# Graph attention on one core: the adjacency turned by transposing DMAs instead of TensorE, masks in pairs of columns, and a re-spaced row normalisation

## The chip, the cores and the metric

The kernel runs on one core of a Trainium2 chip. The metric is the device time of one execution in microseconds, as the median over runs. Times inside an execution come from the profile of one execution. Engines are TensorE (PE, its weight loads are listed apart as PEld), VectorE (DVE), ScalarE (ACT), GpSimd (POOL) and SyncE (SP), which only issues DMAs here.

## What is computed

One graph attention layer with 8 heads over 6144 nodes, a residual and a layer norm. `x` is 6144 x 512 in float32, `adj` is 6144 x 6144 in int32.

```
h = einsum('ni,hif->hnf', x, W)                 # 8 heads, 64 features each
s1 = einsum('hnf,hf->hn', h, a1);  s2 = einsum('hnf,hf->hn', h, a2)
scores = leaky_relu(s1[:, :, None] + s2[:, None, :], 0.2)
att = softmax(where(adj > 0, scores, -9e15), axis=-1)
out = elu(einsum('hnm,hmf->hnf', att, h) as 6144 x 512)
return layernorm(x + out)
```

## The kernel before

The exponential of a leaky relu of a sum is one of two products, depending on the sign of s1 + s2. So for each node pair the kernel needs two bits only: is there an edge, and is the sum positive. For each head it makes two tables V (positive and negative side, 65 columns each with a high and a low half, 130 in all, float16), and each output is a sum of 0/1 masks times V. TensorE does these sums. The mask is the stationary operand (128x128 fp8), V the moving one.

**Loops.** Rows i are cut into 6 blocks of 1024 (`NB`, `IBT` = 8 tiles of 128). For each block come the 8 heads, 48 "heads" in all, numbered n = 8 b + h. A head has 6 segments s of 8 column tiles c each (`SEG`), numbered q = 6 n + s. A segment is 128 matmuls, a head 768 (`accumulate`, L1184).

**Masks.** ScalarE makes tiles 0 to 5 of a segment (`compare`, L536, `ACT_TILES`) and VectorE tiles 6 and 7 (L825, `DVE_TILES`), as bytes in one of four buffers. VectorE then forms the positive mask by an AND with the adjacency bytes (`take_positive`, L838) and the negative one by an XOR (`take_negative`, L846). TensorE waits for `pos_done` and `neg_done`. After a head ScalarE copies the low parts of the sums (`low_parts`, L620) and VectorE joins the high ones (`join`, L879); TensorE's next head waits for that (`evac_a`, `evac_b`).

**Adjacency.** The masks need adjacency transposed: j on the partitions, i along them. `adj` is handled in 24 units of 256 columns per block, 144 in all. SyncE loads a unit (`load_unit`, 1 MB), VectorE turns it into bytes (`cast_unit`, L733), TensorE turns it by 16 small matmuls with a packing matrix `mpack` that puts four rows' bytes into one word (`turn_unit`, L1094), and ScalarE casts the result (`evac_unit`, L527 for the first block, L532 later). The first block's 24 units are made in the prologue and stay in `adjt`. Those of block b + 1 are made during block b, three per head, stored to DRAM (`store_unit`, L431, 256 KB each) and read back four at a time when the old block's segment is no longer needed (`reload`, L438, during the last head of a block and the first of the next).

**The prologue.** In its first part TensorE turns the 48 x tiles (L1105) and computes the scores s1 and s2 (L1115), which are turned back by L1125. In its second part it projects x to h (L1157) while ScalarE and VectorE build V, which goes to DRAM (`v_scratch`). V of the next head is reloaded during each head (L390).

**Order.** All order is written out by hand. Each engine runs its own program; SyncE issues all these DMAs in one order, and a wait of one DMA holds up those behind it. The rows of the first five blocks are normalised during later heads. `LN_AT` says at which segment number q a row tile's sum and statistics are taken (VectorE, `take_rows`); GpSimd then computes the inverse root, ScalarE normalises (`normalise_rows`, L645), and SyncE stores.

## Time and profile before

| | us |
|---|---|
| median of 3 runs (2460.55 to 2465.24) | 2463.09 |
| profiled execution, its own time | 2461.44 |
| its span, first to last instruction | 2459.3 |
| prologue, up to the first aggregation matmul | about 291.6 |
| one head, while adjacency is prepared | 44.90 |

The span is the time between the first and the last instruction; 2.1 us lie around it. Up to 291.6 us the prologue runs, then come 48 heads; units of adjacency are turned in the first 40 of them. The last 20 us are the last head's tail.

### The profile page before, as it was taken

The page shows a single profiled execution, that of the slowest core. Times are in us where ns is not written, and L with a number is a line of the kernel's source. Part 1 is how long each engine was busy: PE and PEld are TensorE (multiplying, and loading weights), DVE is VectorE, ACT ScalarE, POOL GpSimd, SP SyncE. Part 2 cuts the span into 40 slices and gives each one's busy share as a digit, 9 for nine tenths or more (in the row PEclk, how much of TensorE's full clock was granted, in tenths as well). Part 3 has the DMA queues.
Part 4 walks back from the last instruction along what each step waited for, and adds up shares of the span by engine and source line. Part 5 has one row for each costly group of instructions (what it writes and reads, how often), then busy time and mean ns, then how long its engine had stood idle before and what let it go on. Part 6 is the DMA issues. An engine that isn't in the chain of part 4 may idle for free.

```text
span 2459.3 us, 88294 instructions
## 1 busy us (share of the span) xinstructions
PE 2410.1 (98%) x39896; PEld 2270.1 (92%) x39896; DVE 2275.7 (93%) x2181; ACT 2180.9 (89%) x2649; POOL 718.9 (29%) x695
## 2 busy tenths in 40 slices
PE   7999999999999999999999999999999999999996
PEld 3444699999999999999999999999999999999996
DVE  5577899999999999999999999999999999999897
ACT  3398898989989999999999999999999999999895
POOL 0000000000022352443533534435335244253552
PEclk9999999999999999999999999999999999999998
DMA  8488855545756557765567665567655656423221
GB/s 259 155 254 270 289 182 173 192 157 203 264 170 216 196 186 251 252 207 198 169 217 258 223 216 191 193 211 255 234 187 180 215 196 241 172 75 144 89 89 45
DMA packets 308426, 484.20 MB, mean 197 GB/s; under 512 B 56904, under 2 KB 228936, under 8 KB 289608
## 3 DMA queue, kind: packets, MB, share of 16 engines
q1 hardware_dynamic: 303600, 476.95, 56.9%
q8 instruction: 315, 5.16, 0.9%
q10 hardware_dynamic: 4448, 1.57, 0.3%
q14 instruction: 63, 0.52, 0.1%
HBM read 398.20 MB, written 80.28 MB: 195 GB/s over the span
## 4 chain that ended last, share of the span: by engine, by line
PE 91%; DVE 3%; ACT 2%; DMA 1%; issue 1%; POOL 1%; ACTq 0%; SPq 0%; DVEq 0%; POOLq 0%
PE ps L1184 83%; PE ps L1157 4%; PE ps L1094 2%; PE ps L1115 2%; ACT shared L536 1%; DMA adj_in<-in_adj_dram 0%; ACT z L583 0%; DMA shared<-in_L_gnn_W_dram 0%; PE ps L1105 0%; DMA v_scratch<-shared 0%; DVE shared L838 0%; ACTq L548 0%; ACT shared L583 0%; DVE shared L814 0%; DVE shared L825 0%
## 5 line engine op out<-in xcount | busy, mean ns | idle before, releaser
L1184 PE MATMUL ps<-shared 128*128 128x130 f16 x36864 | 2122.5, 220 | 4.6 <-DVE z L879 4.6
L1184 PEld LDWEIGHTS ps<-shared 128*128 128x128 fp8e4 x36864 | 2103.6, 97 | 4.9 <-DVE shared L838 4.5
L536 ACT ACTIVATE shared<-z,n 128x1024 int8<-128x1024 f32 x864 | 916.1, 1139 | 0.0
L536 ACT ACTIVATE shared<-s1b,n 128x1024 int8<-128x1024 f32 x852 | 904.0, 1140 | 6.6 <-DMA v_scratch<-shared 6.6
L838 DVE TENSOR_TENSOR shared<-shared,adjt 128x2048 int32<-128x2048 int32 x288 | 657.5, 2283 | 59.6 <-ACT shared L536 59.6
L846 DVE TENSOR_TENSOR shared<-shared,adjt 128x2048 int32<-128x2048 int32 x288 | 656.9, 2281 | 3.9 <-PE ps L1184 3.9
L1287 POOL TENSOR_SCALAR lt<-lmv 128x1 f32<-128x1 f32 x40 | 99.3, 2484 | 1552.3 <-DVE lmv L928 1552.3
L825 DVE TENSOR_SCALAR shared<-s1b,sc 128x1024 int8<-128x1024 f32 x300 | 210.9, 743 | 0.0
L825 DVE TENSOR_SCALAR shared<-z,sc 128x1024 int8<-128x1024 f32 x288 | 202.7, 745 | 0.0
L733 DVE TENSOR_SCALAR adj_f<-adj_in 128x2048 uint8<-128x2048 int32 x144 | 175.6, 1219 | 25.8 <-DMA adj_in<-in_adj_dram 25.8
L620 ACT ACTIVATE z<-ps 128x585 f32<-128x585 f32 x96 | 63.2, 659 | 143.5 <-PE ps L1184 143.5
L1157 PE MATMUL ps<-shared 128*128 128x512 f32 x384 | 169.3, 596 | 1.1 <-ACT z L583 1.1
L1295 POOL TENSOR_TENSOR lt<-lt 128x1 f32<-128x1 f32 x120 | 163.8, 1365 | 9.4
L1157 PEld LDWEIGHTS ps<-shared 128*128 128x128 f32 x384 | 71.5, 190 | 85.3 <-issue 83.2
L1297 POOL TENSOR_SCALAR lt<-lt 128x1 f32<-128x1 f32 x120 | 133.4, 1111 | 10.5
L1299 POOL TENSOR_TENSOR lscale<-lscale,lt 128x1 f32<-128x1 f32 x120 | 117.7, 981 | 10.0
L1293 POOL TENSOR_TENSOR lt<-lscale 128x1 f32<-128x1 f32 x120 | 95.8, 798 | 9.6
L879 DVE TENSOR_TENSOR z<-ps,z 128x585 f32<-128x585 f32 x96 | 72.8, 759 | 17.6 <-ACT z L620 17.4
L1094 PEld LDWEIGHTS ps<-mpack,adj_f 128*128 128x128 fp8e4 x2304 | 73.3, 96 | 16.0 <-issue 8.9
L1094 PE MATMUL ps<-mpack,adj_f 128*128 128x32 bf16 x2304 | 79.9, 176 | 5.7 <-DVE adj_f L733 5.5
L532 ACT CAST z<-ps 128x512 int32<-128x512 f32 x120 | 68.2, 568 | 0.0
L890 DVE TENSOR_TENSOR z<-z,ac 128x1040 f32<-128x1040 f32 (+1 forms) x49 | 59.4, 1211 | 0.1
(116 smaller groups left out, 886.6 us busy)
## 6 DMA issues: line engine op xcount, KB each, us to landing
shared<-v_scratch SPq DMA_DIRECT2D x144, 1040.0 KB, 8.8
adj_in<-in_adj_dram SPq DMA_DIRECT2D x144, 1024.0 KB, 6.8
adjt_scratch<-z SPq DMA_DIRECT2D x120, 256.0 KB, 6.8
adjt<-adjt_scratch SPq DMA_DIRECT2D x30, 1024.0 KB, 10.4
v_scratch<-z SPq DMA_DIRECT2D x12, 1040.0 KB, 6.4
z<-in_x_dram SPq DMA_DIRECT2D x48, 256.0 KB, 5.6
s1b<-negs_scratch SPq DMA_DIRECT2D x24, 512.0 KB, 6.4
z<-negs_scratch SPq DMA_DIRECT2D x24, 512.0 KB, 6.5
```

The lines of the kernel that those rows point to most:

```text
L536: return act.activation(cmp_i8[(n * NSEG + s) % 4][:, c * IB:(c + 1) * IB], s1b[n % 2], ACT.Sign, bias=n2[:, h, s * SEG + c:s * SEG + c + 1])
L733: dve.tensor_scalar(adj_f8[:, :, :], adj_in[:, g % 2], 0.0, float(ONE_F8), ALU.is_gt, ALU.mult).then_inc(adj_cast, 1)
L825: i = dve.tensor_scalar(cmp_i8[q % 4][:, c * IB:(c + 1) * IB], s1b[n % 2], sc[:, NH + h, s * SEG + c:s * SEG + c + 1], -1.0, ALU.is_lt, AL ...
L838: dve.tensor_tensor(cmp32[q % 4], cmp32[q % 4], adjt32[:, s * SW:(s + 1) * SW], ALU.bitwise_and).then_inc(pos_done, 1)
L846: dve.tensor_tensor(neg32[s % 2], cmp32[q % 4], adjt32[:, s * SW:(s + 1) * SW], ALU.bitwise_xor).then_inc(neg_done, 1)
L1094: i = pe.matmul(ps[:, 6 + parity, at:at + 32], f8[:, t, c * P:(c + 1) * P], mpack[:, :], start=True, stop=True)
L1157: i = pe.matmul(ps[:, 2 + t % 4], xT[:, t, c], Wsb[:, c], start=(c == 0), stop=(c == KC - 1))
L1184: return pe.matmul(ps[:, r // PER_BANK, at:at + REG], m[:, c * IB + t * P:c * IB + (t + 1) * P], V[hp][:, s * SEG + c, sg], start=first, s ...
L1287: pool.tensor_scalar(v, lmv[:, 1:2], EPS, None, ALU.add).then_inc(ln_step, 1)
L1295: pool.tensor_tensor(rr, rr, half, ALU.mult).then_inc(ln_step, 1)
L1297: pool.tensor_scalar(rr, rr, 1.5, None, ALU.add).then_inc(ln_step, 1)
L1299: pool.tensor_tensor(r, r, rr, ALU.mult).then_inc(ln_step, 1)
```

## The change

- The cast bytes are stored as they are, row i after row i, 256 bytes per row and unit (`store_unit` from two buffers of `adj_f8`), for all six blocks, the first too (144 stores in place of 120). They are read back by a transposing DMA on 16-bit elements, one per unit (`turn_unit` is now SyncE's), straight into `adjt`, 144 of them. TensorE's 2304 small matmuls, ScalarE's 144 casts, `mpack` and its scale are gone.
- Since a 16-bit element holds two neighbouring j, partition p of a unit holds j = 2 p and 2 p + 1, with their bytes alternating along i. Masks are written in that layout, with a step of two bytes, and the matmul reads its weights with that step. x tiles are loaded as even and odd rows (`x_pairs`) to match. The scores are turned twice, in each of both orders (12 x 4 more small transposes on TensorE).
- ScalarE takes seven mask tiles in place of six in segments 0 and 4, and VectorE one in place of two.
- In the prologue the unit's cast comes every four x tiles, beginning at tile 11, and SyncE issues per step: load of unit k + 2, store of k, transpose of k - 1. A cast waits for the store of two units before; a transpose waits for its store.
- The last 9 row tiles in place of 6 are spaced 4.6 segments apart, a row is normalised 5 segments after it is taken (4 before, for the last), and none is left behind the loop.

```diff
-ACT_TILES = (0, 1, 2, 3, 4, 5)
-DVE_TILES = (6, 7)
+ACT_TILES = ((0, 1, 2, 3, 4, 5, 6), (0, 1, 2, 3, 4, 5), (0, 1, 2, 3, 4, 5), (0, 1, 2, 3, 4, 5),
+             (0, 1, 2, 3, 4, 5, 6), (0, 1, 2, 3, 4, 5))
+DVE_TILES = ((7,), (6, 7), (6, 7), (6, 7), (7,), (6, 7))
...
-    adjt_d = nc.dram_tensor("adjt_scratch", [(NB - 1) * UNITS, P, 2 * IB], U8, kind="Internal").ap()
+    a8_d = nc.dram_tensor("adj8_scratch", [NB * UNITS, IB, 2 * P], U8, kind="Internal").ap()
...
+        def pairs(area):
+            return area.rearrange("p (q i e) -> p q e i", q=SEG // 2, e=2)
...
+        a8_rows = a8_d.rearrange("u (t p) j -> u p t j", p=P)
...
-        LAST_EVEN = EARLIER - 6
+        LAST_EVEN = EARLIER - 9
         LN_AT = [(i + NH + 1) * NSEG + 4 for i in range(LAST_EVEN + 1)]
-        LN_AT += [LN_AT[LAST_EVEN] + 23 * k // 5 for k in range(1, 6)]
-        LN_LOAD = {q - 4: i for i, q in enumerate(LN_AT)}
+        LN_AT += [LN_AT[LAST_EVEN] + 23 * k // 5 for k in range(1, 9)]
+        LN_LOAD = {q - 3: i for i, q in enumerate(LN_AT)}
         LN_TAKE = {q: i for i, q in enumerate(LN_AT)}
-        LN_NORM = {q + (5 if i < LAST_EVEN else 4): i for i, q in enumerate(LN_AT)}
+        LN_NORM = {q + 5: i for i, q in enumerate(LN_AT)}
...
+            def store_unit(g):
+                sp.wait_ge(adj_cast, g + 1)
+                sp.dma_start(a8_rows[g], adj_f8[:, g % 2]).then_inc(adj_stored[g % 2], 16)
+
+            def turn_unit(g):
+                b, k = g // UNITS, g % UNITS
+                for e in range(2):
+                    sp.wait_ge(adj_stored[e], (g + 2 - e) // 2 * 16)
+                sp.dma_start_transpose(adjt16[:, k * IB:(k + 1) * IB], a8_d[g].bitcast(U16)
+                                       ).then_inc(adjt_loaded[k // 4], 16)
...
             def reload(b, s):
                 sp.wait_ge(neg_done, ((b - 1) * NH + NH - 1) * NSEG + s + 1)
...
+                for g in range(b * UNITS + 4 * s, b * UNITS + 4 * s + 4):
+                    turn_unit(g)
...
-                return act.activation(cmp_i8[(n * NSEG + s) % 4][:, c * IB:(c + 1) * IB], s1b[n % 2], ACT.Sign,
+                return act.activation(cmp_i8[(n * NSEG + s) % 4][:, c // 2, c % 2], s1b[n % 2], ACT.Sign,
...
             def cast_unit(g):
                 dve.wait_ge(adj_loaded[g % 2], (g // 2 + 1) * 16)
-                if g:
-                    dve.wait_ge(adj_turned, g)
+                if g >= 2:
+                    dve.wait_ge(adj_stored[g % 2], g // 2 * 16)
...
-                        return pe.matmul(ps[:, r // PER_BANK, at:at + REG], m[:, c * IB + t * P:c * IB + (t + 1) * P],
+                        return pe.matmul(ps[:, r // PER_BANK, at:at + REG], m[:, c // 2, c % 2, t * P:(t + 1) * P],
...
-                    g = UNITS + n * UPH + s // 2
-                    if s % 2 == 0 and g < NB * UNITS:
-                        turn_unit(g, g % 2)
```

ScalarE's program of one head in the middle, before. L536 is a mask tile, L532 the cast of a turned unit, L620 the low parts, L645 a normalised row, L629 and L631 belong to the head's elu:

```order
L536 ACTIVATE shared<-s1b,n 128x1024 x2
L532 CAST z<-ps 128x512
L536 ACTIVATE shared<-s1b,n 128x1024 x10
L620 ACTIVATE z<-ps 128x585
L536 ACTIVATE shared<-s1b,n 128x1024 x2
L620 ACTIVATE z<-ps 128x585
L536 ACTIVATE shared<-s1b,n 128x1024 x2
L532 CAST z<-ps 128x512
L536 ACTIVATE shared<-s1b,n 128x1024 x5
L645 ACTIVATE shared<-shared,lshift,lscale 128x512
L536 ACTIVATE shared<-s1b,n 128x1024 x5
L532 CAST z<-ps 128x512
```

The same place after (L535 is the mask tile, L610 the low parts, L635 the row):

```order
L535 ACTIVATE shared<-s1b,n 128x1024 x13
L610 ACTIVATE z<-ps 128x585
L535 ACTIVATE shared<-s1b,n 128x1024 x2
L610 ACTIVATE z<-ps 128x585
L535 ACTIVATE shared<-s1b,n 128x1024 x7
L635 ACTIVATE shared<-shared,lshift,lscale 128x512
L535 ACTIVATE shared<-s1b,n 128x1024 x13
```

The three casts are gone from the head, and 13 mask tiles stand where 12 did, once in segments 0 and 1 and once in segments 3 and 4. The two low-part copies still have two mask tiles between them.

SyncE's program at a block's end before, where the last head of block 0 goes over into the first of block 1. L390 loads V, L363 a unit of adjacency, L431 stores a turned unit, L438 reads four back:

```order
L363 DMA adj_in<-in_adj_dram 128x8x256
L431 DMA adjt_scratch<-z 128x2048
L438 DMA adjt<-adjt_scratch 128x4x2048 x2
L390 DMA shared<-v_scratch 128x4160
L363 DMA adj_in<-in_adj_dram 128x8x256
L431 DMA adjt_scratch<-z 128x2048
L438 DMA adjt<-adjt_scratch 128x4x2048 x2
L390 DMA shared<-v_scratch 128x4160
L363 DMA adj_in<-in_adj_dram 128x8x256
L431 DMA adjt_scratch<-z 128x2048
L438 DMA adjt<-adjt_scratch 128x4x2048
```

The same place after (L359 loads a unit, L370 stores its bytes, L376 transposes one unit, L414 loads V):

```order
L359 DMA adj_in<-in_adj_dram 128x8x256
L370 DMA adj_scratch<-adj_f 128x8x256
L376 DMA_TRANSPOSE adjt<-adj_scratch 128x1024 x8
L414 DMA shared<-v_scratch 128x4160
L359 DMA adj_in<-in_adj_dram 128x8x256
L370 DMA adj_scratch<-adj_f 128x8x256
L376 DMA_TRANSPOSE adjt<-adj_scratch 128x1024 x8
L414 DMA shared<-v_scratch 128x4160
L359 DMA adj_in<-in_adj_dram 128x8x256
L370 DMA adj_scratch<-adj_f 128x8x256
L376 DMA_TRANSPOSE adjt<-adj_scratch 128x1024 x4
```

Each reload of four units has become four transposes in the same place of the queue, and the stores stand where they stood.

## Rows read from the trace of the kernel before

**Rows 1.** The page, part 1: busy time of each engine, share of the span, instructions.

```profile
PE 2410.1 (98%) x39896; PEld 2270.1 (92%) x39896; DVE 2275.7 (93%) x2181; ACT 2180.9 (89%) x2649; POOL 718.9 (29%) x695
```

**Rows 2.** Head windows: length; PE, PEld, DVE, ACT, POOL busy (count); clock, DMA share, GB/s.

```profile
847.93:892.83 44.90, 44.90 (x819) 44.90 (x818) 43.98 (x39) 42.03 (x44) 17.74 (x17) 1.00 0.58 192
982.63:1027.53 44.90, 44.90 (x819) 44.90 (x818) 43.97 (x39) 42.03 (x44) 17.47 (x17) 1.00 0.84 286
```

**Rows 3.** The chain that ended last, pieces: start us, us, what.

```profile
354.03 14.52 PE ps L1184 x256
368.55 0.39 PE ps L1094 x16
368.94 14.68 PE ps L1184 x256
...
2075.14 182.16 PE ps L1184 x3200
2305.38 46.42 PE ps L1184 x768
```

**Rows 4.** Waits, between 291 and 2075, then of the whole span: total, times, longest.

```profile
ACT z L620 <- PE ps L1184: 119.1, 78, 4.4
...
ACT shared L645 <- POOL lshift L1303: 20.1, 3, 10.2
...
PE ps L1184 <- DVE z L879: 4.6, 2, 4.4
```

**Rows 5.** The window of the prologue, columns as in rows 2.

```profile
0.00:291.60 291.60, 266.73 (x1259) 127.22 (x1259) 202.49 (x373) 192.36 (x576) 1.94 (x14) 0.99 0.77 238
```

**Rows 6.** A window of 50 us around TensorE's longest pause, columns as in rows 2.

```profile
2260.00:2310.00 50.00, 45.60 (x765) 45.46 (x763) 43.10 (x39) 43.99 (x45) 18.39 (x17) 0.94 0.33 120
```

**Rows 7.** Groups by line and shape: count | busy us, mean ns of one | idle before.

```profile
L536 ACT ACTIVATE shared<-s1b,n 128x1024 int8<-128x1024 f32 x852 | 904.0, 1140 | 6.6 <-DMA v_scratch<-shared 6.6
L532 ACT CAST z<-ps 128x512 int32<-128x512 f32 x120 | 68.2, 568 | 0.0
L825 DVE TENSOR_SCALAR shared<-z,sc 128x1024 int8<-128x1024 f32 x288 | 202.7, 745 | 0.0
```

**Rows 8.** Groups by line of VectorE between 109 and 118 us.

```profile
L781 DVE TENSOR_SCALAR z<-z 128x384 f16<-128x384 f32 x2 | 1.9, 1126 | 0.0
...
L778 DVE TENSOR_SCALAR z<-z 128x384 f32<-128x384 f32 x2 | 0.6, 351 | 0.0
```

**Rows 9.** DMA: queue 1 of the span, issues, and queue 10 from 0 to 20 us.

```profile
q1 hardware_dynamic: 303600, 476.95, 56.9%
...
adjt_scratch<-z SPq DMA_DIRECT2D x120, 256.0 KB, 6.8
adjt<-adjt_scratch SPq DMA_DIRECT2D x30, 1024.0 KB, 10.4
...
q10 hardware_dynamic: 4448, 1.57, 40.3%
```

**Rows 10.** The chain in the prologue, pieces.

```profile
48.93 0.34 PE ps L1125 x4
...
50.49 0.49 ACT adjt L527
```

**Rows 11.** SyncE's waits from 291 to 2075; SyncE's timeline; VectorE's cast in the timeline.

```profile
SPq L363 <- DVE adj_f L733: 842.6, 78, 13.5
...
964.41 2.66 SPq L438 DMA_DIRECT2D adjt<-adjt_scratch  x2
...
976.42 0.37 SPq L363 DMA_DIRECT2D adj_in<-in_adj_dram  x1
...
977.53 2.78 SPq L438 DMA_DIRECT2D adjt<-adjt_scratch  x2
...
993.82 0.37 SPq L438 DMA_DIRECT2D adjt<-adjt_scratch  x1
...
1004.02 1.21 DVE L733 TENSOR_SCALAR adj_f<-adj_in 128x2048 uint8<-128x2048 int32 x1
```

More of the change, by code:

```diff
@@ L146, in bass_gat @@
         dtab = z[:, 15488:15488 + NT * NH * 8].bitcast(F16).rearrange("p (t h s l) -> p t h s l", t=NT, h=NH, s=2)
-        u_, t2_, t3_, s1r = (zf(1536 * k, NH * NT) for k in range(4))
+        u_, t2_, t3_ = (zf(1536 * k, NH * NT) for k in range(3))
         t1_ = zf(8320, NH * NT)
@@ L151, in bass_gat @@
         s1b = [s1b0[:, :], zf(0, IB)]
-        adj_st = [z[:, 4096 + 2048 * k:6144 + 2048 * k] for k in range(2)]
         raw = zf(8192, 18 * D1).rearrange("p (r f) -> p r f", f=D1)
@@ L369, in load_x, with step @@
                     sp.wait_ge(x_normed, t - XR + 1)
-                sp.dma_start(xs[:, t % XR], x_r[t]).then_inc(x_loaded[t % XR], 16)
+                sp.dma_start(xs[:, t % XR], x_pairs[t // 2, t % 2]).then_inc(x_loaded[t % XR], 16)
+            def store_unit(g):
[7 more added lines that the diff above has]
+                                       ).then_inc(adjt_loaded[k // 4], 16)
+            def step(k):
+                load_unit(k + 2)
+                store_unit(k)
+                if k == 7:
+                    sp.wait_ge(wn_ready, 1)
+                if k == 11:
+                    sp.wait_ge(x_normed, NT)
+                if k == UNITS // 2 + 1:
+                    sp.wait_ge(sc_ready, 4)
+                if k == O_TOP // (2 * IB) + 1:
+                    for e in range(2):
+                        sp.wait_ge(v_stored[e], MOVED // 4 * 16)
+                    sp.wait_ge(lo_made, 2 * MOVED)
+                if k:
+                    turn_unit(k - 1)
             for t in range(NT):
@@ L400, in _ @@
                 if k is not None:
-                    load_unit(k + 2)
+                    step(k)
                 if t % (2 * SEG) == 2 * SEG - 1:
@@ L459, in _ @@
                         load_y()
+                    if s == NSEG - 1 and 0 < n <= EARLIER:
+                        store_elu(n - 1)
                     if n * NSEG + s in LN_STORE:
@@ L472, in _ @@
                         reload(b, NSEG - 1)
-                    if s == NSEG - 1 and 0 < n <= EARLIER:
-                        store_elu(n - 1)
-            for q in range(NQ, NQ + 6):
-                if q in LN_STORE:
-                    store_rows(LN_STORE[q])
             by_act = by_dve = 0
@@ L593, in _ @@
                 h_tile(t)
-                k = late_unit(t)
-                if k is not None:
-                    if k == O_TOP // (2 * IB):
-                        for e in range(2):
-                            act.wait_ge(v_stored[e], MOVED // 4 * 16)
-                        act.wait_ge(lo_made, 2 * MOVED)
-                    evac_unit(k)
                 for q in range(MADE):
@@ L674, in _ @@
                         low_parts(n - 1, 0)
-            for q in range(NQ, NQ + 6):
-                if q in LN_NORM:
-                    normalise_rows(LN_NORM[q])
             low_parts(NHEADS - 1, 0)
@@ L815, in low_halves, with compare @@
                                              vhf[g], ALU.mult, ALU.add).then_inc(lo_made, 1)
-            def compare(n, s, tiles=DVE_TILES, last=True):
+            def compare(n, s, tiles=None, last=True):
                 h = n % NH
@@ L1084, in _ @@
         def _(pe):
-            def turn_unit(g, parity):
-                pe.wait_ge(adj_cast, g + 1)
-                if g >= 2:
-                    pe.wait_ge(adj_evac, g - 1)
-                f8 = adj_f8[:, :, :].bitcast(F8)
-                for c in range(2):
-                    for t in range(IBT):
-                        at = c * 256 + t * 32
-                        i = pe.matmul(ps[:, 6 + parity, at:at + 32], f8[:, t, c * P:(c + 1) * P], mpack[:, :],
-                                      start=True, stop=True)
-                i.then_inc(adj_turned, 1)
             pe.wait_ge(ident_made, 1)
@@ L1232, in path @@
                 pe.wait_ge(g_h_made, NT * 2)
-                n2_ = sc[:, NH:2 * NH, :].rearrange("p h t -> p (h t)")
-                for c in range(NH * NT // P):
-                    i = pe.transpose(ps[:, 0, c * P:(c + 1) * P], n2_[:, c * P:(c + 1) * P], id32[:, :])
-                i.then_inc(g_s2_turned, 1)
-                pe.wait_ge(g_s2_copied, 1)
+                pe.wait_ge(pool_made, 2)
                 with pe.Fori(0, NT * NH) as n:
```

138 lines of the change are left out of this document (39 added, 99 removed).

## The prediction

> **What bounds the kernel now.** I read the page first. TensorE is busy for 98% of the span, VectorE for 93%, ScalarE for 89% [rows 1]. Such shares are means, so I went on to the windows, one head of 44.90 us at a time [rows 2]. In the forty heads that still prepare adjacency TensorE never pauses (44.90 of 44.90 at clock 1.00), while VectorE has 43.97 and ScalarE 42.03 to do. So TensorE sets the pace, VectorE is 0.9 us behind it and ScalarE 2.9. The chain says the same in pieces: 256 aggregation matmuls in 14.52 to 14.68 us, then 16 turning matmuls in 0.39 us, in strict alternation [rows 3]. Three such insertions per head are 1.18 us. The late heads without them confirm it: 3200 matmuls in 182.16 us are 56.9 ns each, 43.72 us for the 768 of a head, and 44.90 - 43.72 = 1.18. ScalarE's largest wait in this stretch, 119.1 us, is for TensorE's sums [rows 4]: that is slack, not a limit.
>
> The first 291.6 us are another stage. TensorE is busy 266.73 us of it, but the DMA engines are busy for 0.77 of it, 224.5 us [rows 5]. That stage has two limits near each other. Near the end, one interruption stands out: TensorE waits 4.4 us at one place (4.6 in all) for the sums to be taken away, behind ScalarE, which had waited up to 10.2 us for GpSimd's row statistics [rows 4]. The granted clock is 0.94 over the 50 us around it, and the next 768 matmuls take 46.42 us instead of 43.72 [rows 3, 6].
>
> **The change part by part.** *TensorE in the heads.* 120 units of 16 matmuls go, 40 heads x 1.18 us = 47.2 us. Nothing is queued in their place. The gain counts in full only if VectorE and ScalarE finish a head in 43.72 us.
>
> *ScalarE per head.* It loses three casts of 0.568 us (1.70) and gains two compares, 38 in place of 36. Busy time over count is 904.0/852 = 1.06 us each, so +2.12 [rows 7]. 42.03 - 1.70 + 2.12 = 42.45 us, 97.1% of 43.72. *VectorE per head.* It loses two compares at 202.7/288 = 0.70 us [rows 7]: 43.97 - 1.41 = 42.56 us, 97.3% of 43.72. It runs today at 97.9% of its head without making TensorE wait, so I take both engines to fit. ScalarE is the less sure one. Its slack shrinks from 2.9 to 1.3 us, and it must be at hand when a head ends to copy the low parts; two compares stand between the two copies, before and after. I charge 3 us in the whole run for this.
>
> *Masks with a byte step of two.* Compares now write every second byte, and the weight loads read every second byte. The trace has no such access. The nearest rows are writes with a large step: 384 two-byte values scattered 64 bytes apart take 1126 ns, against 351 ns for the same instruction with dense output [rows 8]. So the bounds are nothing and a factor of 3.2. A step of two bytes is much nearer to dense, so I take nothing. The Trainium skill, "SBUF — State Buffer" (its note on SBUF cachelines), explains where such a cost begins: accesses stay at full rate while at least two fall into one 16-byte line, which a step of 64 bytes breaks and a step of two does not. By that rule the price here is nothing as well; rows and rule agree on the scattered write. For the weight loads, the turning pairs bound a dense load from above: 0.39 us/16 = 24 ns [rows 3]. If a strided load took twice that it would still hide behind a 56.9 ns matmul; at four times (98 ns) it would not.
>
> *DMA work.* In all this S and X are the time for which one unit (256 KB) occupies all 16 engines, for the new store and for the transposing read. A plain price comes from the page: queue 1 moved 476.95 MB in 56.9% of 2459.3 us, 2.93 us per MB, 0.77 us a unit. The new store goes in rows of 256 bytes, 1024 per unit. Small packets are seen at the start: 4448 packets filled 40.3% of 16 engines for 20 us, 29 ns each, which is 1.86 us for 1024 [rows 9]. So S lies between 0.77 and 1.86; I take 1.3. No transposing DMA is in the trace. Below, X can't be under the 0.77 of a plain read. Above, if every two-byte element became a packet at 29 ns, it would be 131072 x 29/16 ns = 237 us. It reads 256-byte rows as the store writes them, so I take the store's neighbourhood, X = 1.5. This is the choice on which the forecast rests.
>
> *The first stage.* TensorE and ScalarE save: 15 units between the projection tiles at 0.39 us (5.9), and in eight early rounds 0.39 + 0.49 us of turning and cast, less 0.34 for the doubled transposes of the scores [rows 10], 4.3; together some 10 us, to 281.6. But DMA work grows to 224.5 + 24 x (1.3 + 1.5) = 291.7 us. The stage can't be shorter than its DMA work, so I expect no gain here: it stays at 291.6. At X = 0.77 it would give most of the 10 us.
>
> *The block transitions.* Before, five of six 1 MB reloads are issued between 964.41 and 993.82; a pair takes SyncE up to 2.78 us [rows 11], behind transfers already queued. Now 24 transposes take their places, 8 + 8 + 4 + 4. An ordinary head has the engines at 0.58, one with reloads in it at 0.84 [rows 2], so 0.42 is free for the transposes. By the third group, 29 us after the first, 16 X is queued and 12 us of it are worked off. What suffers first is the adjacency load behind them: one issued at 976.42 is cast at 1004.02 [rows 11], 27.6 us later, and it needs 3 us itself. So up to 16 X - 12 = 24.6, X = 2.3, nothing waits; at X = 1.5 the backlog is 12 us. V has a whole head of cover. SyncE's own queue: its 842.6 us of waiting for casts in 1783 us [rows 11] covers 24 issues even at 1.4 us each. The new wait of the cast for the store of two units before has the same cover. Where this cover is gone, VectorE's cast stands in front of the next compare, the masks come late, and TensorE stops.
>
> *Last rows spread.* Rows are now normalised five segments after they are taken, which gives GpSimd's chain one segment of 7.3 us more; ScalarE waited 10.2 us at worst. I expect the interruption to go: 4.6 us plus 46.42 - 43.72 = 2.7 us, together 7.3.
>
> **Sum.** 2461.44 (the profiled execution's time) - 47.2 - 7.3 + 3 + 0 = 2409.9. The median of the runs is 1.65 us above the profiled execution, so 2412.
>
> **The rivals.** (a) *Forecast*, X up to about 2: 2393 to 2435. Chance 0.66.
> (b) *ScalarE becomes the bound* and gives a part back. If copying the low parts costs it a forced wait of 2 us per head, a head takes 44.45 us and 40 heads lose 29 us: about 2440. For it: a slack of 1.3 us. Against it: VectorE lives with 0.9. Chance 0.06.
> (c) *The transposes are somewhat slow*, X = 2 to 2.6: the first stage grows by 24 us per us of X, and from 2.3 on each transition by 20. At 2.6, a quarter of the 10.4 us in which a reload of four units lands [rows 9], the first stage is 318 us (+26) and the five transitions cost 30: 2412 + 26 + 30 = 2468. The gain is gone at X = 2.55 (+25, +25, 2462), the point from which it decides. Chance 0.06.
> (d) *The transposes are slow*: each occupies the engines as long as a 256 KB store takes to land today, X = 6.8 [rows 9]. First stage 224.5 + 24 x 8.1 = 419 (+127), transitions 5 x 20 x 4.5 = 450: about 2990, slower. Chance 0.17. The Trainium skill has rules on both sides. "VectorE: DVE Perf Modes" (The three transpose paths) gives a DMA transpose of 128x128 two-byte values 1309 ns; a unit is eight of them, by estimate 10.5 us if they follow each other, slower still than this rival. "DMA: Bandwidth & Descriptors" (Rules for kernel authors) gives 261 GB/s, by estimate 1.0 us a unit, the first-stage gain too. No row here decides between them.
> (e) *Strided bytes cost*: if ScalarE's compares took 10% longer, 38 x 0.11 = 4 us per head, 46.5 us instead of 43.72, 48 x 2.8 = 134 us: 2546. Chance 0.05.
>
> **Numbers.** Under 0.2% (5 us) two runs of this kernel can't be told apart. Faster: all of (a), (b) and some two thirds of (c), 0.76. Same: 0.02. Slower: 0.22. The range starts at 2392 and has to leave out most of (d) above; it ends at 2530, with little under 0.2 left out. The likeliest case's own range is 2393 to 2435.
>
> **What would show it.** Right: heads of 43.7 us with TensorE at full share; VectorE and ScalarE at 42.5; the compares at 1.06 and 0.70 us and 56.9 ns a matmul, unchanged; a first stage of about 292 us with DMA near 1; no wait of VectorE's cast for its load at the transitions; no gap in TensorE after 2000 us. Wrong: waits of the cast or of the first masks of a block for DMAs every eighth head (c, d), with transposes that land after more than some 10 us; longer compares or weight loads (e); a TensorE that waits for VectorE's join at each head (b); gaps in TensorE also bring the clock down, as they did here once.

## The result: slower by 0.9%, and the profile after

| | before | after |
|---|---|---|
| median of the runs (us) | 2461.82 (2459.61 to 2465.24) | 2483.14 (2481.56 to 2483.57) |
| span of the profiled execution (us) | 2459.3 | 2481.4 |

The ratio is 1.0086, 95% interval 1.007 to 1.0102. Forecast were 2412 us and faster. The page after, parts 1 and 3, which answers [rows 1, 9]:

```profile
PE 2372.0 (96%) x37640; PEld 2223.0 (90%) x37640; DVE 2224.9 (90%) x2086; ACT 2211.5 (89%) x2600; POOL 716.7 (29%) x688
...
q1 hardware_dynamic: 572320, 489.75, 68.1%
```

No engine is busier in share than TensorE, and TensorE's share fell from 98 to 96%: something makes it wait. The windows (length; PE, PEld, DVE, ACT, POOL busy; clock, DMA share, GB/s) show where. A head in the middle, in answer to [rows 2], then the first stage in three stretches, then a transition between blocks in two:

```profile
850.00:893.70 43.70, 43.70 (x771) 43.70 (x769) 42.84 (x37) 42.71 (x44) 17.57 (x17) 1.00 0.62 201
...
0.00:100.00 100.00, 72.13 (x314) 35.25 (x315) 54.92 (x123) 33.70 (x56) 0.43 (x6) 0.93 0.98 273
100.00:140.00 40.00, 38.49 (x124) 15.86 (x123) 15.57 (x29) 12.87 (x40) 0.43 (x1) 1.00 0.26 57
140.00:300.00 160.00, 148.27 (x335) 62.96 (x334) 119.20 (x199) 122.44 (x418) 0.00 (x0) 0.99 1.05 284
990.00:1050.00 60.00, 60.00 (x1059) 60.00 (x1057) 56.44 (x49) 58.98 (x61) 17.56 (x17) 1.00 1.08 236
1050.00:1065.00 15.00, 8.35 (x148) 8.17 (x145) 7.17 (x7) 12.01 (x12) 5.36 (x3) 0.89 1.09 258
```

An ordinary head takes 43.70 us with TensorE busy all of it. The loss is in two other places. In the first 100 us the DMA engines stand at 0.98 and TensorE has 72.13 us of work done. (The share adds up the time that packets took, and can pass 1.00.) At the end of each block they stand at 1.08 for 60 us, and then TensorE stops for almost half of 15 us. TensorE's timeline (start, length, matmuls, idle before) gives the first three of those stops (the other two are 9.10 and 2.06 us), the start of aggregation ahead of them, and the last matmuls:

```profile
302.16 5.67 PE L1140 MATMUL ps<-shared 128*128 128x130 f16 x96
...
359.58 10.62 PE L1140 MATMUL ps<-shared 128*128 128x130 f16 x183 [2.81 <-DVE z L856]
...
706.46 9.11 PE L1140 MATMUL ps<-shared 128*128 128x130 f16 x128 [4.35 <-DVE shared L823]
...
1065.76 8.85 PE L1140 MATMUL ps<-shared 128*128 128x130 f16 x128 [7.41 <-DVE shared L823]
...
1424.27 3.92 PE L1140 MATMUL ps<-shared 128*128 128x130 f16 x43 [6.66 <-DVE shared L823]
...
2374.28 87.59 PE L1140 MATMUL ps<-shared 128*128 128x130 f16 x1536 [1.32 <-DVE z L856]
```

The row at 359.58 is the second head's first matmul. Before, the first 128 aggregation matmuls began at 280.53, and not at the 291.6 of the table of times, where the first head's second segment begins; the turning at 323.49 followed the 640th matmul, and 128 more from 323.89 bring the second head to about 331.2. The last 1536 matmuls before ran from 2352.03 for 87.56 us. A stop also costs clock: the 128 matmuls behind the one of 7.41 us take 8.85 us, and 7.50 behind the one of 2.06, and the granted clock from 1050 to 1065 is 0.89.

**Where 22 us came from.** To the end of the first head +28.4 (331.2 to 359.6). From there to the end of the last aggregation matmul it is 2108.4 us before (to 2439.6) and 2102.3 after (to 2461.9). At 43.72 us a head, 47 heads are 2054.8, so before lost 53.6 there (39 heads of turning, 46, and the interruption near 2300, 7), after 47.5, of which 46 lie around the five transitions. The tail is 0.2 shorter. 28.4 - 53.6 + 47.5 - 0.2 = 22.1, the difference of the spans. So the gain of the forecast is there, and two new losses of 28 and 46 us took its place.

**What TensorE waits for.** The waits (total, times, longest), in answer to [rows 4]:

```profile
DVE shared L898 <- DMA shared<-elu_scratch: 38.8, 4, 12.1
...
PE ps L1140 <- DVE shared L823: 31.7, 7, 9.1
...
DVE shared L815 <- DMA adjt<-adj_scratch: 8.9, 1, 8.9
```

At four of the five transitions VectorE waits for a row of the normalisation (`elu_scratch`, L898) that SyncE loaded late, and the masks (L815, L823) are queued behind it. At the first, where no rows are normalised yet, it waits 8.9 us for the masks' adjacency. SyncE's timeline (start, length, DMA) over the second transition shows why it was late, and the row of L376 the least, median and longest issue of the 144 transposing reads:

```profile
1002.47 0.43 SPq L359 DMA_DIRECT2D adj_in<-in_adj_dram  x1
...
1003.63 17.34 SPq L376 DMA_TRANSPOSE adjt<-adj_scratch  x8
...
1022.12 0.43 SPq L359 DMA_DIRECT2D adj_in<-in_adj_dram  x1
...
1025.10 11.04 SPq L376 DMA_TRANSPOSE adjt<-adj_scratch  x4
...
1042.69 11.13 SPq L376 DMA_TRANSPOSE adjt<-adj_scratch  x4
...
1054.49 0.42 SPq L448 DMA_DIRECT2D shared<-elu_scratch  x1
```

```profile
L376 SPq DMA_TRANSPOSE adjt<-adj_scratch x144: 1159/1258/8506, 41.8 to 2131.9; - x144
```

Before, two reads of 1 MB took SyncE 2.78 us [rows 11]. Now eight transposing ones take it 17.34. Most take 1.25 us, but the first behind an adjacency load takes 5 to 8.5. In the first stage every round has such a one. The round at 47 us, then how long its one load (L359) took to land:

```profile
47.17 1.93 SPq L366 DMA_DIRECT2D z<-in_x_dram  x4
49.15 0.42 SPq L359 DMA_DIRECT2D adj_in<-in_adj_dram  x1
...
50.71 6.65 SPq L376 DMA_TRANSPOSE adjt<-adj_scratch  x1
57.46 0.53 SPq L366 DMA_DIRECT2D z<-in_x_dram  x1
```

```profile
DMA to landing us min/median/max: 8.4/8.4/8.4
```

The load issued at 49.15 lands at 57.55, and the transposing read leaves SyncE at 57.36, 0.2 us earlier. The load issued at 1022.12 lands 10.1 us later, at 1032.2; the first read of the group at 1025.10 leaves at 1032.1. The same holds for all 22 such reads of the first stage: each leaves SyncE 0.1 to 0.2 us before the load ahead of it lands. While SyncE is held, the next x tiles aren't asked for, nor is the next store; and the cast of a unit waits for the store of two units before. VectorE's wait for that store between 0 and 330 us:

```profile
DVE adj_f L717 <- DMA adj_scratch<-adj_f: 31.3, 12, 5.8
```

Of these 31.3 us 25.5 lie in the first 100.

### The profile page after: what moved, and what is told of

It reads as the page before. It is cut to its first block, busy times and chain, and to the rows that moved or that the text cites. A ratio compares the mean times of both kernels' runs of the same rounds, so it can differ in the third digit from the quotient of the medians.

```text
span 2481.4 us, 83612 instructions
## 1 busy us (share of the span) xinstructions
PE 2372.0 (96%) x37640; PEld 2223.0 (90%) x37640; DVE 2224.9 (90%) x2086; ACT 2211.5 (89%) x2600; POOL 716.7 (29%) x688
## 3 DMA queue, kind: packets, MB, share of 16 engines
q1 hardware_dynamic: 572320, 489.75, 68.1%
## 4 chain that ended last, share of the span: by engine, by line
PE 48%; ACT 3%; DVE 3%; DMA 2%; issue 1%; SPq 1%; POOL 1%; DVEq 0%; ACTq 0%; POOLq 0%
PE ps L1140 48%; ACT shared L535 3%; DMA adj_scratch<-adj_f 1%; SPq L376 1%; DVE shared L815 1%; DVE shared L823 0%; DMA shared<-elu_scratch 0%; POOL lscale L1238 0%; DVE shared L804 0%; DVE z L856 0%; ACT adj_in L630 0%; POOL lshift L1242 0%; DVE adj_f L717 0%; POOL lt L1226 0%; DVE lstats L900 0%
## 5 line engine op out<-in xcount | busy, mean ns | idle before, releaser
L535 ACT ACTIVATE shared<-z,n 128x1024 int8<-128x1024 f32 x912 | 960.7, 1145 | 0.0
L535 ACT ACTIVATE shared<-s1b,n 128x1024 int8<-128x1024 f32 x899 | 947.3, 1145 | 9.4 <-DMA v_scratch<-shared 9.4
L815 DVE TENSOR_TENSOR shared<-shared,adjt 128x2048 int32<-128x2048 int32 x288 | 659.2, 2289 | 76.9 <-ACT shared L535 64.7
L823 DVE TENSOR_TENSOR shared<-shared,adjt 128x2048 int32<-128x2048 int32 x288 | 658.2, 2285 | 4.2 <-PE ps L1140 3.8
L717 DVE TENSOR_SCALAR adj_f<-adj_in 128x2048 uint8<-128x2048 int32 x144 | 175.8, 1221 | 31.3 <-DMA adj_scratch<-adj_f 31.3
L804 DVE TENSOR_SCALAR shared<-s1b,sc 128x1024 int8<-128x1024 f32 x253 | 180.7, 750 | 0.0
L804 DVE TENSOR_SCALAR shared<-z,sc 128x1024 int8<-128x1024 f32 x240 | 171.6, 751 | 0.0
L610 ACT ACTIVATE z<-ps 128x585 f32<-128x585 f32 x96 | 63.3, 660 | 106.2 <-PE ps L1140 106.2
L1232 POOL TENSOR_TENSOR lt<-lscale 128x1 f32<-128x1 f32 x120 | 128.7, 1072 | 9.6
L1234 POOL TENSOR_TENSOR lt<-lt 128x1 f32<-128x1 f32 x120 | 119.2, 993 | 9.4
L1236 POOL TENSOR_SCALAR lt<-lt 128x1 f32<-128x1 f32 x120 | 99.5, 829 | 10.5
L898 DVE TENSOR_TENSOR shared<-shared 128x512 f32<-128x512 f32 x40 | 27.5, 687 | 38.8 <-DMA shared<-elu_scratch 38.8
L1229 POOL TENSOR_SCALAR lscale<-lt 128x1 int32<-128x1 int32 x40 | 57.1, 1428 | 3.2
L1066 PE MATMUL ps<-id,z 128*128 128x128 f32 x192 | 31.5, 305 | 25.7 <-DMA z<-in_x_dram 17.9
```

The lines of the kernel that those rows point to most:

```text
L535: return act.activation(cmp_i8[(n * NSEG + s) % 4][:, c // 2, c % 2], s1b[n % 2], ACT.Sign, bias=n2[:, h, s * SEG + c:s * SEG + c + 1])
L717: dve.tensor_scalar(adj_f8[:, g % 2], adj_in[:, g % 2], 0.0, float(ONE_F8), ALU.is_gt, ALU.mult).then_inc(adj_cast, 1)
L804: i = dve.tensor_scalar(cmp_i8[q % 4][:, c // 2, c % 2], s1b[n % 2], sc[:, NH + h, s * SEG + c:s * SEG + c + 1], -1.0, ALU.is_lt, ALU.mult)
L815: dve.tensor_tensor(cmp32[q % 4], cmp32[q % 4], adjt32[:, s * SW:(s + 1) * SW], ALU.bitwise_and).then_inc(pos_done, 1)
L823: dve.tensor_tensor(neg32[s % 2], cmp32[q % 4], adjt32[:, s * SW:(s + 1) * SW], ALU.bitwise_xor).then_inc(neg_done, 1)
L1232: pool.tensor_tensor(rr, r, r, ALU.mult).then_inc(ln_step, 1)
```

## The experiments

The first batch asked what holds the transitions, and what each part is worth.

**Rows loaded earlier.**

```
-        LN_LOAD = {q - 3: i for i, q in enumerate(LN_AT)}
+        LN_LOAD = {q - (4 if i <= LAST_EVEN else 3): i for i, q in enumerate(LN_AT)}
```

> The changed kernel with one number back: the x and elu rows for the row normalisation are loaded four segments ahead instead of three (three only for the last rows), so that in the first head of a block they stand ahead of the four transposes of the last segment in SyncE's order. Theory A (order in SyncE's queue): VectorE's 38.8 us of waiting for the row loads in four block transitions go, TensorE's pauses there with them, about 2483 - 30 = 2453 us. Theory B (the 16 DMA engines are full for some 75 us at a transition, whatever comes first): the row loads stop being waited for but V, adjacency or the masks' adjacency come late in their place, 2475 to 2483 us.

Measured: 2471.38 us, ratio to before 1.0041 (1.0029 to 1.0052). VectorE's waits between 300 and 2160 us:

```profile
DVE shared L815 <- DMA adjt<-adj_scratch: 37.5, 5, 9.7
DVE shared L898 <- DMA shared<-elu_scratch: 2.5, 2, 2.2
```

The wait for the row is gone (38.8 to 2.5), and the one for the masks' adjacency stands in its place (8.9 to 37.5, once per transition). It gives 12 us at the median; its ten runs spread from 2464.62 to 2479.66. So it is theory B's mechanism, with a little more gain than it allowed. The row was the last to arrive, and not by much: all of that queue was late.

**All transposing reads as plain ones, in long rows.**

```
-                sp.dma_start_transpose(adjt16[:, k * IB:(k + 1) * IB], a8_d[g].bitcast(U16)
+                sp.dma_start(adjt[:, k * 2 * IB:(k + 1) * 2 * IB], a8_d[g].rearrange("(p t) j -> p (t j)", p=P)
...
```

> The changed kernel with every transposing read replaced by a plain read of the same 256 KB in 2048-byte rows, which leaves the adjacency unturned (the output is of a scrambled graph; the work is the same). The stores, the masks' byte step and the order stay. If the price is in the transposing reads (about 1.6 us of all DMA engines and 1.25 us of SyncE's issue each, against 0.77 and 0.4): prologue 20 us shorter, four of five transition pauses gone, about 2435 us. If the price is in the new stores in 256-byte rows and in the prologue's new waits between cast, store and load: no more than 10 us less, 2473 us or above.

Measured: 2410.21 us, ratio 0.9788 (0.9772 to 0.9805). Aggregation begins at 276.8, and one piece of the chain is

```profile
331.80 1748.70 PE ps L1140 x30720
```

that is, 40 heads of 43.72 us with no pause. Whatever costs 73 us, it hangs on these reads; the masks, the split and the rows don't slow these heads. The gain is 25 us more than was expected from the prices of engine time and issue.

**The same in the first block alone.** The edit stands under `if g < UNITS:`.

> As the run before, but plain reads only for the first block's 24 units, in the prologue (its adjacency stays unturned); the other 120 are transposed. If the prologue's 22 us come from the transposing reads' share of full DMA engines: aggregation starts 15 to 20 us earlier than in the changed kernel and the transitions stay, 2463 to 2468 us. If they come from the stores and waits: 2478 to 2483.

Measured: 2452.48 us, ratio 0.9962 (0.9946 to 0.9977), 31 us less than the change and better than both expectations; aggregation begins at 281.5, 21 us sooner. The seven runs spread from 2446.68 to 2459.45, so the 31 is good to some 5 us.

**The same in the later blocks alone.** The edit stands under `if g >= UNITS:`.

> Edit: the changed kernel with the transposing reads of the later blocks (120 units) put in place by plain reads of 2048-byte rows; the 24 of the first block stay transposing. The later blocks' bytes are then not turned and the numbers differ. If the pauses at the transitions and the longer first stage are two separate losses, this one should win back the transitions alone: 2483 less the 73 us of the run with all reads plain plus the 31 us of the run with the first block's plain, 2440. First stage stays at 302 us. If they were coupled (a late prologue shifting the row loads), it would be under 2430 or over 2455.

Measured: 2439.85 us, ratio 0.9916 (0.9903 to 0.993), 43 us less. The pauses are gone and aggregation begins at 302.5. 31 + 43 = 74 against the 73 of both together: two separate losses that add up, as expected, within the spread of the run before.

**Plain reads in rows of 256 bytes.** The same bytes in the transposing read's row length, without transposing.

```
+                sp.dma_start(adjt[:, k * 2 * IB:(k + 1) * 2 * IB].rearrange("p (t j) -> p t j", t=IBT),
+                             a8_rows[g]).then_inc(adjt_loaded[k // 4], 16)
```

> The changed kernel with every transposing read replaced by a plain read in 256-byte rows, the transposing read's own row length (the adjacency stays unturned, the output is of a scrambled graph). If the short rows are the price: nearer to the changed kernel, 2450 us or more. If it is the transposing itself, by issue or by engine time: near the plain reads in long rows, 2410 to 2420 us.

Measured: 2434.46 us, ratio 0.9888 (0.9871 to 0.9904). The time lies between both expectations, and each is right in one place. Aggregation begins at 300.2, as late as with transposing reads, and at the five transitions some 7 us are lost in place of 46 (in the profiled run, the slowest of the four). So short rows alone bring the first stage's loss, and at the transitions it is the transposing. SyncE's timeline shows no such clear divide. At 50 us a round takes 9.8 us here too: the read holds SyncE for 4.2 us in place of 6.7, but the four x tiles behind it take 3.9 in place of 1.9. And in the second transition eight plain short reads hold it for 15.2 us against 17.3. Plain DMAs are held as well, then, and a small difference in the hold goes with a large one in the pauses.

**The row schedule alone, on the kernel before.** `LAST_EVEN`, the rows' spacing, `LN_NORM` and `LN_STORE` as in the change, the store of the elu ahead of the row loads, rows loaded four segments ahead.

> The kernel before with the new row schedule alone (nine last rows 4.6 segments apart, normalised five segments after they are taken, none behind the loop, the elu store ahead of the row loads). If the one interruption of TensorE near 2300 us goes as forecast (4.6 us of pause and 2.7 us of slower matmuls): 2461.8 - 7.3 = 2454.5 us. If ScalarE's wait only moves: 2460 to 2463.

Measured: 2452.14 us, ratio 0.9962 (0.9948 to 0.9977), 9 us less. The window of [rows 6]:

```profile
2260.00:2310.00 50.00, 50.00 (x883) 50.00 (x881) 48.23 (x43) 46.89 (x49) 25.32 (x22) 1.00 0.38 137
```

TensorE has 50.00 in place of 45.60 and the clock is 1.00 in place of 0.94: the interruption is gone.

**The old split of the mask tiles, in the change.**

```
+ACT_TILES = ((0, 1, 2, 3, 4, 5),) * 6
+DVE_TILES = ((6, 7),) * 6
```

> The changed kernel with the mask tiles divided as before, six for ScalarE and two for VectorE in every segment. VectorE then has 43.97 us of work per head against TensorE's 43.74: if VectorE becomes the bound, 40 x 0.25 = 10 us more, 2493 us, and the transitions recover more slowly. If its slack was not needed: 2483 us.

Measured: 2498.57 us, ratio 1.0148 (1.0131 to 1.0165), 15 us more than the change where 10 were expected. A head in the middle:

```profile
850.00:893.70 43.70, 43.48 (x764) 43.34 (x762) 43.60 (x38) 40.22 (x42) 17.53 (x17) 1.00 0.62 202
```

VectorE has 43.60 of 43.70 and TensorE no longer 43.70: the new split was needed.

**x tiles issued by ScalarE**, to free SyncE of them in the first stage (the `dma_start` of tiles 8 and on moves behind ScalarE's copy of the tile).

> The changed kernel with the loads of x tiles 8 to 47 issued by ScalarE, behind its copy of the tile whose place they take, in place of SyncE. Theory Q (SyncE's queue is held by the transposing DMAs, 9.6 us per round of four tiles where a round took 6.85): x is no longer late, the first part of the prologue gets up to 15 us shorter, about 2470 us. Theory D (the DMA engines are full): no gain, 2480 to 2485 us.

Measured: 2484.85 us, ratio 1.0092 (1.0075 to 1.0109): no gain, and aggregation begins at 302.9. That is theory D's forecast, but the run isn't a clean test. In the first 100 us TensorE's wait for x tiles falls from 17.9 to 6.2 us, as theory Q has it, and its wait for ScalarE's copy of a tile rises from 7.7 to 22.0: the issue now stands in ScalarE's program, and waits there for VectorE to be done with the old tile. With the loads still ahead of them, the transposing reads of the first 100 us now take SyncE still longer:

```profile
L376 SPq DMA_TRANSPOSE adjt<-adj_scratch x6: 4900/8546/11502, 41.4 to 91.3; - x6
```

**The reads by themselves.** A kernel with nothing but DMAs.

> A kernel that computes nothing of the layer (its output is a copy of x) and measures one unit of 256 KB by itself on SyncE's queue: eight stores in 2048-byte rows, eight in 256-byte rows, eight plain reads in 2048-byte rows, eight in 256-byte rows, eight transposing reads, each group waited for at its end; then transposing reads one at a time, behind a plain read in flight, behind a landed plain read, and behind two 1 MB adjacency loads. Theory Q (a transposing DMA that follows plain DMAs holds SyncE's queue until they are done): 1.2 to 1.3 us of issue for each in the row of eight, 5 us or more behind plain DMAs in flight. Theory D (the engines' time is the price): the issue grows only with what is queued, and eight transposing reads take 8 x 1.6 us or more of engine time, more than the eight plain reads in 256-byte rows at 1.2 us each. In the kernel's prologue each took 5.3 to 7.3 us to issue.

Measured, by SyncE's timeline (eight reads in long rows, eight in rows of 256 bytes, then a transposing read behind two loads of 1 MB):

```profile
19.44 3.66 SPq L38 DMA_DIRECT2D plain<-plain_scratch  x8
27.79 7.67 SPq L41 DMA_DIRECT2D plain<-adj_scratch  x8
...
106.20 1.01 SPq L45 DMA_DIRECT2D adj_in<-in_adj_dram  x2
107.25 4.08 SPq L35 DMA_TRANSPOSE turned<-adj_scratch  x1
```

Eight in a row take SyncE twice as long in short rows as in long ones, but the first of the eight short ones takes 0.39 us and the median 1.03, so it is a price of those ahead. Alone a transposing read takes 1.16 us, behind one plain read in flight 1.2 to 1.7, behind two loads 4.0 to 4.3. So there is a hold, smaller than theory Q asked for. Theory D's engine time isn't there: eight transposing reads take 1.5 us of all engines each (share 0.91 over 12.87 us), and eight plain ones in short rows take 1.5 as well (1.06 over 11.34).

**The transposing reads spread over the heads.** The second batch tested the cause by a cure. Each later unit is turned into a small staging buffer soon after its store, stored turned, and read back four at a time in plain reads, as before.

```
+            def turn_staged(m):
+                g = UNITS + m
...
+                sp.dma_start_transpose(adj_st[m % 2].bitcast(U16), a8_d[g].bitcast(U16)
+                                       ).then_inc(st_turned[m % 2], 16)
+            def store_turned(m):
...
+                sp.dma_start(adjt_d[m], adj_st[m % 2]).then_inc(st_stored[m % 2], 16)
             def reload(b, s):
...
-                for g in range(b * UNITS + 4 * s, b * UNITS + 4 * s + 4):
-                    turn_unit(g)
+                sp.dma_start(adjt[:, s * RB:(s + 1) * RB].rearrange("p (u i) -> p u i", u=4),
+                             adjt_d[m:m + 4].rearrange("u p i -> p u i")).then_inc(adjt_loaded[s], 16)
```

> Edit: the changed kernel, but each later unit is turned by its transposing read half a slot after its store into a small staging buffer, during the ordinary heads, stored turned (256 KB) and read back with three others in one plain read of 1 MB at the block's end; rows loaded four segments ahead. More DMA work in all (120 stores and 30 plain reads on top, some 180 us of all engines). Theory A (what costs is that 20 transposing reads come in one head, where they fill SyncE's queue and the engines): the pauses go, 2483 - 46 = 2437, first stage unchanged at 302 us. Theory B (the sum of DMA work, or each transposing read wherever it stands, costs): no better than 2471, pauses spread over all heads.

Measured: 2439.72 us, ratio 0.9917 (0.9904 to 0.9931). The head of a transition, and the staged reads' issue; the chain again has 30720 matmuls in one piece, 1748.71 us:

```profile
985.00:1028.70 43.70, 43.70 (x771) 43.70 (x769) 42.83 (x37) 42.68 (x44) 17.52 (x17) 1.00 1.08 308
```

```profile
L471 SPq DMA_TRANSPOSE z<-adj_scratch x120: 1160/1162/4201, 342.7 to 2061.0; - x120
```

It is theory A's forecast. All pauses are gone, although the share of the DMA engines is that of the change (1.08) and they move more at it (308 GB/s against 236). So neither the share nor the sum of DMA work made the pauses, but the reads standing together at the block's end. Half a slot behind its store a read takes 1.162 us at the median. SyncE isn't free in this head either: one store of cast bytes takes it 6.12 us and one staged read 4.20. But nothing takes 17 us in a row. That it is SyncE's hold by which the group costs fits the timelines; no run changed the hold and nothing else.

**Casts every six x tiles**, on top of it, so that three of eight early units fall between 100 and 120 us (the steps left over are issued behind the x tiles).

```
-            return (t - 11) // 4 if t >= 11 and t % 4 == 3 and (t - 11) // 4 <= EARLY else None
+            return (t - 11) // 6 if t >= 11 and (t - 11) % 6 == 0 else None
```

> Edit: as the staged kernel, and in the first stage the casts come every six x tiles in place of four, so that three of the eight early units are loaded, stored and turned in the stretch of 100 to 120 us in which the DMA engines were at 0.18 to 0.57. If the first stage is bound by the work that lies before 100 us and not by its sum, it starts aggregating about 10 us sooner, near 292, and the whole is 2427. If it is bound by the sum of DMA work or by what follows 140 us, it stays at 302 and 2437.

Measured: 2426.79 us, ratio 0.9858 (0.9843 to 0.9873), as expected. Aggregation begins at 294.99, 8 us sooner. Up to 140 us VectorE's wait for the store of two units before falls from 27.5 to 8.7 us. That wait is a candidate for the cause too, beside the x tiles that come late.

**What a transposing read waits for.** Another kernel with nothing but DMAs.

> A kernel of its own with nothing but DMAs (output left empty but for a copy of x): a transposing read alone; behind one load of 1 MB on the same queue, and a second transposing read behind it; a plain read in rows of 256 bytes, and one in long rows, behind the same load; a transposing read behind a store in rows of 256 bytes; and a transposing read while ScalarE's queue has the load. Four times each. In the changed kernel the issue of the first transposing read behind a load ends 0.1 to 0.2 us before that load lands. Theory H (a transposing read is not taken while a DMA ahead of it on its queue is under way, up to a remainder): issue takes as long as the load ahead needs to land, 4 to 6 us in place of 1.2, the second 1.2; behind the store likewise, some 5 to 8 us; with the load on the other queue 1.2. Theory I (it only needs room, as a plain read does): the read in short rows and the transposing one take the same behind a load, both 1 to 3 us.

Measured. Rows are: a transposing read alone; first and second behind one load of 1 MB; a plain read in short rows behind it (in long rows it takes the same); a transposing read behind a short-row store; one with the load on ScalarE's queue.

```profile
L72 SPq DMA_TRANSPOSE turned<-adj_scratch x4: 1161/1162/1252, 18.2 to 27.5; - x4
...
L77 SPq DMA_TRANSPOSE turned<-adj_scratch x4: 1597/1916/2029, 31.3 to 52.5; - x4
...
L51 SPq DMA_TRANSPOSE turned<-adj_scratch x4: 2487/2691/2875, 33.3 to 54.2; - x4
...
L57 SPq DMA_DIRECT2D plain<-adj_scratch x4: 583/584/584, 59.4 to 78.1; - x4
...
L96 SPq DMA_TRANSPOSE turned<-adj_scratch x4: 1322/1325/1327, 107.6 to 119.5; - x4
...
L102 SPq DMA_TRANSPOSE turned<-adj_scratch x4: 1160/1161/1162, 125.1 to 141.8; - x4
```

```profile
30.82 0.40 SPq L61 DMA_DIRECT2D adj_in<-in_adj_dram  x1
31.27 2.03 SPq L77 DMA_TRANSPOSE turned<-adj_scratch  x1
33.34 2.49 SPq L51 DMA_TRANSPOSE turned<-adj_scratch  x1
```

Theory H is half right. The load on another queue costs nothing (1.161), so it is what stands ahead on the same queue. But the first read behind a single load takes 1.9 us and not 4 to 6; the second is held, until 35.83, 0.2 us before the load lands (30.82 + 5.2 = 36.0), and in the three repeats 0.1 to 0.2 us before. Behind a store it takes 1.3 and not 5 to 8. Theory I falls too: a plain short read takes 0.58 there. It looks as if a transposing read needs more room on its queue than a plain one, and as if in the kernel, where x tiles, a load and a store stand ahead, too little is left for the first. That is a guess: no run varied the room, or showed what it is counted in.

**The transposing read first in each step of the first stage**, on top of the last version.

```
-                load_unit(k + 2)
-                store_unit(k)
...
                 if k:
                     turn_unit(k - 1)
+                load_unit(k + 2)
+                store_unit(k)
```

> Edit: the version with staging and casts every six x tiles, and in the first stage each step issues the transposing read of unit k - 1 first, then the load of unit k + 2 and the store of unit k; before, it stood last, behind both. Theory H: it is then held by x tiles alone (they land after 4.3 us) and not by the load (6 to 7 us); if what SyncE is held for bounds the first stage, the stage gets 5 to 10 us shorter: aggregation starts near 286, the whole 2419. If the engines' work bounds it (share 1.0 to 1.1 in those windows), nothing changes: 2427.

Measured: 2419.32 us, ratio 0.9826 (0.9813 to 0.984). Reads of the first block before this edit, after it, and the first aggregation matmul:

```profile
L380 SPq DMA_TRANSPOSE adjt<-adj_scratch x24: 1438/6347/7403, 44.4 to 318.5; - x24
```

```profile
L380 SPq DMA_TRANSPOSE adjt<-adj_scratch x24: 1160/1330/5559, 43.0 to 309.3; - x24
...
283.93 5.67 PE L1166 MATMUL ps<-shared 128*128 128x130 f16 x96
```

From 6.35 to 1.33 us at the median, and aggregation 11 us sooner, with the same DMAs; 7.5 us of it reach the end. The granted clock of the first 100 us, 0.93 in the change, is 1.00. So 11 us of this stage were what SyncE was held for, and not the engines' work. What it delayed were the x tiles: in the first 100 us TensorE's wait for them falls from 12.3 to 7.2 us and VectorE's from 29.2 to 20.1, while the cast's wait for its store, up to 140 us, rises from 8.7 to 11.9. This is the fastest version that computes the whole: 64 us under the change and 42 under the kernel before.

## Why the prediction was wrong

**Right.** *The heads*: 43.72 forecast, 43.70 measured with TensorE full, and 40 of them in one piece of 1748.70 us where the reads don't disturb. *Both engines fit*: VectorE 42.84 and ScalarE 42.71 against 42.56 and 42.45; TensorE pauses in no ordinary head, so the 3 us charged for it weren't needed, and rival (b) is out. *Bytes with a step of two*: this is nothing, as taken. Mask tiles take 1145 ns at the mean against 1140 [rows 7], and the weight loads hide as ever:

```profile
L535 ACT ACTIVATE shared<-s1b,n 128x1024 int8<-128x1024 f32 x899 | 947.3, 1145 | 9.4 <-DMA v_scratch<-shared 9.4
```

Rival (e) is out. The Trainium skill, "SBUF — State Buffer" (its note on SBUF cachelines), said the same, and the trace agrees. *Last rows*: 7.3 forecast, 9 measured on the kernel before.

**The size of S and X was not what failed.** With nothing else under way the engines' time is small. Windows of the last DMA kernel, four transposing reads, then a store and a transposing read:

```profile
18.00:30.80 12.80, 0.00 (x0) 0.00 (x0) 0.00 (x0) 1.00 0.41 82
...
107.00:111.10 4.10, 0.00 (x0) 0.00 (x0) 0.00 (x0) 1.00 0.60 128
```

X = 12.8 x 0.41/4 = 1.31 us and S + X = 4.1 x 0.60 = 2.5, against 1.5 and 2.8. In the kernel queue 1 grew from 56.9% of 2459.3 us to 68.1% of 2481.4, 290 us or 2.0 a unit; with the 1.3 a unit of the stores and reads it replaced, S + X = 3.3. Against the plain-read variant (62.3% of 2408.3 us) the queue's time is 1.3 a unit more, which with the 0.77 of a plain read makes X 2.1 in the loaded kernel, under-priced, but below the 2.3 from which the prediction saw a cost at the transitions. In its sum for the first stage the 0.6 would be 14 us, still faster as a whole, and the windows of that stage show no such excess (276 us against 291.7, below). Rival (d), X = 6.8, is out, and so is the rule of "VectorE: DVE Perf Modes" in the Trainium skill (The three transpose paths), by which a unit would take an estimated 10.5 us: alone one lands after 3.1. The 261 GB/s of "DMA: Bandwidth & Descriptors" in the Trainium skill (it stands under Latency and other measured facts), by estimate 1.0 us, is near the 1.31.

**The steps that failed.** (1) *"The stage can't be shorter than its DMA work, so I expect no gain here: it stays at 291.6."* The sum of the DMA work was, if anything, put too high: 98 + 10.4 + 168 = 276 us by the three windows above, to 300 us, against 291.7. But a sum is a lower bound, and was used as the value. The work was not where the room was: 0.98 for 100 us, then 0.26 for 40. And SyncE, which asks for the x tiles, was held for 5 to 7 us in each round. Nor was the cast's new wait covered here: the prediction says that it "has the same cover" as in the heads, and it came to 31.3 us; what it cost is not shown, since the last version has more of it by 140 us than the one before, 11.9 against 8.7, and is faster. Cost: aggregation 22 us later (28 to the end of the first head) in place of 0. Moving the work gave 8 us of aggregation's start (from about 303 to 295), moving the held read ahead of the load 11 more. The 291.6 itself was misread: aggregation began at 280.5 before.

(2) *"So up to 16 X - 12 = 24.6, X = 2.3, nothing waits"*, and *"SyncE's own queue: ... covers 24 issues even at 1.4 us each."* The cover was worked out for one DMA, the adjacency load, and in the engines' time alone. The issue was priced as if all took the same: 1.25 us is right for most, but the first behind each load takes 5 to 8.5. SyncE's waiting, a sum over 1783 us, says nothing of one stretch of 70 us. What came late was neither the load nor V, but the row of the normalisation, which by `q - 3` stands behind the last group, and right behind it the masks' adjacency itself, which the prediction didn't list. Cost: 46 us in place of 0. Rival (c) named this place, but with the engines' backlog as its mechanism and a threshold in engine time. That threshold was not the one that counts, since the staged version runs with more DMA work and no pause.

So the sign turned on two costs of 28 and 46 us put at nothing. That the plain-read variant takes 2410.2, near the forecast of 2412, shows that the gain in the heads was rightly counted, and nothing about the transposing reads; the fastest version with the whole computation comes to 2419.3.

## What to carry to other kernels

A DMA has two prices: the time of the engines, and the time for which it holds the engine that issues it, with all that is queued behind. The second depends on what stands ahead on the same queue, so price it at each place and follow each DMA behind it to who waits, the rarely used ones too. A sum of work against a stage's length is only a lower bound: look by windows where the room lies. When a slow operation comes in bursts at a deadline, spreading it through a staging buffer can pay even if it adds traffic.

## What the runs showed of the hardware

- A transposing read of 256 KB takes 1.16 us to issue and 3.1 to land alone. In the first stage, behind x tiles or stores of V, a load of 1 MB and a store on its queue, the issue took 5.3 to 7.3 us, and ended 0.1 to 0.2 us before the load landed, 22 times out of 22. With the load on another queue it took 1.16.
- Behind one load, a plain read leaves after 0.58 us where two transposing ones take 1.9 and 2.7.
- In a row of eight, reads in rows of 256 bytes take twice the issue of long ones, 0.96 us against 0.46 (7.67/8, 3.66/8); the first of them takes 0.39, and a single one behind a load 0.58 like a long one. In the kernel, plain reads in short rows cost 24 us over long ones, nearly all in the first stage (300.2 against 276.8).
- A transposing read occupies the engines as long as a plain one in rows of 256 bytes when eight follow each other: 1.5 us each of all 16.
- A DMA share of 1.08 for a whole head doesn't say that the engines are at their limit: they moved 236 GB/s at it in the change and 308 in the staged version, with TensorE at full share.
